# Vision-tower kernel: key weights moved into the moving tile, six-term x blocks for all heads, an earlier x load, new slot numbers

## The edit

The weights of the unit matmuls no longer hold keys but parts of x, so that they serve all eight heads. The key weights `wk`, split in three bfloat16 parts, stand in rows 0 to 95 of the moving tile `flat`, written once in the prologue (`weigh`, `fill`). A block has 16 columns of x and six terms (x1, x2, x1, x2, x1, x3), hence 96 rows; a unit has four matmuls of 256 columns in place of two of 512. The per-batch multiplication by `wk` and the splitting of its 512 columns go; the parts of x are made once for each pair (128 columns). A batch needs four transposes and one copy of 96x512 to `kT`, in place of sixteen and two of 96x1024. The x load of a pair is issued after the fourth group of units of an iteration, for the pair three ahead, in place of at the start of an iteration for the pair two ahead. 57 units in place of 56 are shared. The `memset` of `spare` becomes a semaphore increment. The matmuls for q can lie in two slots and the five of the experts' output too; the slots of most side tasks are renumbered.

```diff
+BLOCK = 16
+BLOCKS = LAT // BLOCK
+TERMS = 6
+ROWS = TERMS * BLOCK
...
-SHARED = [(0, 2, 4, 6), (0, 2, 4, 6), (1, 4, 7), (1, 3, 5), (0, 2, 4, 6), (0, 2, 4, 6), (0, 2, 4, 6), (0, 2, 4, 6),
-          (0, 2, 4, 6), (0, 2, 4, 6), (0, 4), (1, 3, 5), (0, 2, 4), (0, 2, 4, 6), (0, 3, 6), (1, 3, 5)]
+SHARED = [(0, 2, 4, 6), (0, 2, 4, 6), (1, 3, 5), (0, 2, 4, 6), (0, 2, 4, 6), (0, 2, 4, 6), (1, 3, 5), (0, 2, 4, 6),
+          (0, 2, 4, 6), (0, 2, 4, 6), (0, 4), (2, 4, 6), (0, 2, 4, 6), (0, 2, 4, 6), (0, 3, 6), (0, 2, 4)]
...
-LAST_AFTER = 18
+LAST_AFTER = 17
...
-K_POOL = Steps("k rest1 part3")
-K_ACT = Steps("part1 part2 kTa kTb")
-K_PE = Steps("kTa kTb")
+X_POOL = Steps("rest1 part3")
+X_ACT = Steps("part1 part2")
+K_ACT = Steps("kT")
+K_PE = Steps("kT")
...
-KQ_AT = dict(k=0, part1=7, rest1=5, part2=20, part3=17, kTa=25, kTb=30, q=13, qpart1=13, qrest1=13, qpart2=27,
-             qpart3=34)
-AT_AT = dict(vf=0, vb=8, exp=16, exp_len=9, rden=24, scale=30, scale_len=11, turna=41, turnb=44, pv=47, pv_len=7,
-             half=52, sum=53, tanh=54, gate=57)
+KQ_AT = dict(kT=21, q=13, q_len=1, qpart1=12, qrest1=13, qpart2=28, qpart3=29)
+AT_AT = dict(vf=0, vb=7, v_len=0, turn_len=0, exp=20, exp_len=7, rden=27, scale=30, scale_len=12, turna=42, turnb=44,
+             pv=47, pv_len=7, half=53, sum=54, tanh=55, gate=56)
 SECOND = 66
-EX_AT = dict(fan=60, h2=60, rstd=56, x=68, turn=70, route=76, pick=75, turnoh=81, hida=84, hidb=86, out=89, back=99)
-NORM_AT = dict(stat=0, rstd=11, x=18, turn=27, hx=73)
-HAND_AT = dict(xT=9, hx=60)
-TOK_AT = dict(copy=5, a=9, conv1=20, len1=22, b=44, conv2=54, len2=11, c=68, conv3=78, len3=29, d=108, turn=120,
-              out=124, root=0, gap=7)
+EX_AT = dict(fan=59, h2=60, rstd=59, x=63, turn=69, route=75, pick=75, turnoh=81, hida=84, hidb=86, hid_len=0, out=90,
+             out_len=1, back=98)
+NORM_AT = dict(stat=2, rstd=7, x=18, turn=24, part1=22, rest1=22, part2=25, part3=24, hx=80)
+HAND_AT = dict(xT=8, hx=58)
+TOK_AT = dict(copy=3, a=9, conv1=20, len1=22, b=43, conv2=53, len2=12, c=67, conv3=75, len3=34, d=110, turn=121,
+              out=126, root=0, gap=7)
...
-        k = sb("k", [T, HEADS, 2, 32])
-        kparts = sb("kparts", [T, HEADS, 2, 3, 32], BF16)
-        kT = sb("kT", [T, 2, HEADS, 2, T], BF16)
+        xrest = sb("xrest", [T, 2 * LAT])
+        xparts = sb("xparts", [T, 2 * BLOCKS, TERMS, BLOCK], BF16)
+        kT = sb("kT", [T, 2, BLOCKS, T], BF16)
+        wparts = sb("wparts", [T, 3, HW], BF16)
+        wrest = sb("wrest", [T, HW])
+        wpick = sb("wpick", [T, HW])
+        pattern = sb("pattern", [T, HEADS, BLOCKS, BLOCK], BF16)
...
-        psU = ctx.enter_context(nc.psum_tensor("psU", [T, PLACES, 2, SB, 32], F32))
+        psU = ctx.enter_context(nc.psum_tensor("psU", [T, PLACES, BLOCKS, SB, BLOCK], F32))
...
             def prologue():
                 load_x(1)
+                load_x(2)
 
                 sp.wait_ge(queries_pool, Q_POOL.after(0, "qpart3"))
                 for half in range(HALVES):
                     load_flat(0, half)
 
-            def iteration(i, late=True, tokens=True, ahead=True):
-                if tokens:
-                    load_x(i + 2)
+            def iteration(i, late=True, more=True, ahead=True):
                 for j in range(4 * CHUNKS):
                     half = j + HALVES
                     if half < 4 * CHUNKS or ahead:
                         sp.wait_ge(made, SLOTS * i + 4 * (j + 1))
                         load_flat(half // (2 * CHUNKS) % 2, half % (2 * CHUNKS))
+                    if j == 3 and more:
+                        load_x(i + 3)
...
-                for hf in range(2):
-                    lo = hd % 4 * LAT + hf * 32
-                    mm = nc.tensor.matmul(psU[:, slot % PLACES, hf], kT[0:99, b, hd, hf, :],
-                                          flat[0:99, half % HALVES, :, lo:lo + 32], start=True, stop=True)
+                for m in range(BLOCKS):
+                    lo = hd % 4 * LAT + m * BLOCK
+                    mm = nc.tensor.matmul(psU[:, slot % PLACES, m], kT[0:ROWS + 3, b, m, :],
+                                          flat[0:ROWS + 3, half % HALVES, :, lo:lo + BLOCK], start=True, stop=True)
...
-                for n, name in enumerate(("kTa", "kTb")):
-                    if slot == KQ_AT[name]:
-                        take_bank(keys_act, K_ACT.after(g, name))
-                        pe.wait_ge(keys_pool, K_POOL.after(g, "part3"))
-                        for m in range(8):
-                            mm = nc.tensor.transpose(
-                                psZb[0:96, m * T:m * T + T],
-                                kparts[:, 4 * n + m // 2, m % 2, :, :].rearrange("p a w -> p (a w)"), ident_b[:, :])
-                        mm.then_inc(keys_pe, 1)
-                if slot == KQ_AT["q"]:
-                    take_bank(queries_dve, Q_DVE.after(g, "qrest1"))
-                    pe.wait_ge(norm_act, NORM_ACT.after(p, "turned"))
-                    nc.tensor.matmul(psZ[:, :], x1T[0:65, b * T:b * T + T], wqv[0:65, 0:HW],
-                                     start=True, stop=True).then_inc(queries_pe, 1)
+                if slot == KQ_AT["kT"]:
+                    take_bank(keys_act, K_ACT.after(g, "kT"))
+                    pe.wait_ge(parts_pool, X_POOL.after(p, "part3"))
+                    for m in range(BLOCKS):
+                        mm = nc.tensor.transpose(
+                            psZb[0:ROWS, m * T:m * T + T],
+                            xparts[:, BLOCKS * b + m, :, :].rearrange("p a w -> p (a w)"), ident_b[:, :])
+                    mm.then_inc(keys_pe, 1)
+                for m in spread(slot, KQ_AT["q"], KQ_AT["q_len"], 2):
+                    if m == 0:
+                        take_bank(queries_dve, Q_DVE.after(g, "qrest1"))
+                        pe.wait_ge(norm_act, NORM_ACT.after(p, "turned"))
+                    mm = nc.tensor.matmul(psZ[:, m * HALF:m * HALF + HALF], x1T[0:65, b * T:b * T + T],
+                                          wqv[0:65, m * HALF:m * HALF + HALF], start=True, stop=True)
+                    if m == 1:
+                        mm.then_inc(queries_pe, 1)
...
-                nc.scalar.activation(absd[:, c % GROUPS, :, u], psU[:, slot % PLACES], ACT.Abs).then_inc(a_abs, 1)
+                nc.scalar.activation(absd[:, c % GROUPS, :, u],
+                                     psU[:, slot % PLACES].rearrange("p (n a) s w -> p n (a s w)", n=2), ACT.Abs).then_inc(a_abs, 1)
...
+                xs = x1[:, :, :].rearrange("p b (m w) -> p (b m) w", w=BLOCK).unsqueeze(2)
+                rs = xrest[:, :].rearrange("p (m w) -> p m w", w=BLOCK).unsqueeze(2)
+                if slot == NORM_AT["part1"]:
+                    act.wait_ge(norm_act, NORM_ACT.after(p, "x1"))
+                    if not (isinstance(p, int) and p == 0):
+                        act.wait_ge(keys_pe, K_PE.after(2 * p - 1, "kT"))
+                    nc.scalar.activation(xparts[:, :, 0:5:2, :], xs.broadcast_to([T, 2 * BLOCKS, 3, BLOCK]),
+                                         ACT.Copy).then_inc(parts_act, 1)
+                if slot == NORM_AT["part2"]:
+                    act.wait_ge(parts_pool, X_POOL.after(p, "rest1"))
+                    nc.scalar.activation(xparts[:, :, 1:4:2, :], rs.broadcast_to([T, 2 * BLOCKS, 2, BLOCK]),
+                                         ACT.Copy).then_inc(parts_act, 1)
...
-                if slot == KQ_AT["part1"]:
-                    act.wait_ge(keys_pool, K_POOL.after(g, "k"))
-                    nc.scalar.activation(kparts[:, :, :, 0, :], k[:, :, :, :], ACT.Copy).then_inc(keys_act, 1)
-                if slot == KQ_AT["part2"]:
-                    act.wait_ge(keys_pool, K_POOL.after(g, "rest1"))
-                    nc.scalar.activation(kparts[:, :, :, 1, :], k[:, :, :, :], ACT.Copy).then_inc(keys_act, 1)
-                for n, name in enumerate(("kTa", "kTb")):
-                    if slot == KQ_AT[name] + 1:
-                        act.wait_ge(keys_pe, K_PE.after(g, name))
-
-                        if not (isinstance(p, int) and p == 0):
-                            act.wait_ge(made, SLOTS * (p - 1) + 64 * (b + 1))
-                        nc.scalar.activation(kT[0:96, b, 4 * n:4 * n + 4, :, :].rearrange("p h a t -> p (h a t)"),
-                                             psZb[0:96, 0:8 * T], ACT.Copy).then_inc(keys_act, 1)
+                if slot == KQ_AT["kT"] + 1:
+                    act.wait_ge(keys_pe, K_PE.after(g, "kT"))
+
+                    if not (isinstance(p, int) and p == 0):
+                        act.wait_ge(made, SLOTS * (p - 1) + 64 * (b + 1))
+                    nc.scalar.activation(kT[0:ROWS, b, :, :].rearrange("p m t -> p (m t)"),
+                                         psZb[0:ROWS, 0:BLOCKS * T], ACT.Copy).then_inc(keys_act, 1)
...
-                                        absd[:, c % GROUPS, 0, 0:len(heads), :, 0:WIDTH],
```

(166 more changed lines are left out.)

## The computation

```python
# h: tokenizer output, x = layernorm(h), per batch [128 tokens, 64]
v = (x @ wqv_w.T + wqv_b).reshape(b, t, 3 * 8, 64)
q, vf, vb = v[:, :, :8], v[:, :, 8:16], v[:, :, 16:]
k = x[:, :, None, :] * wk[None, None]              # 8 heads, one weight per head and column
a[b, s, t, h] = -sum_w |q[b, s, h, w] - k[b, t, h, w]| / 8
a = softmax over s of concat(a, 0)                 # then two einsums with vf and vb
y = (o * sigmoid(1.702 * o)) @ fanin_w.T + fanin_b # h + x + y goes to the expert layer
```

## Where the time went without the edit

| what | value |
|---|---|
| median of three runs | 3925.82 us |
| the profiled execution's own time | 3925.79 us |
| its span in the profile | 3923.8 us |
| TensorE busy / VectorE busy | 3487.9 us (89%) / 3383.7 us (86%) |
| ScalarE busy / GpSimd busy | 2720.3 us (69%) / 2610.8 us (67%) |
| mean granted TensorE clock | 0.928 |
| 2000 to 2120 us, of 120.00 us: TensorE, VectorE, ScalarE, GpSimd busy | 107.88, 105.29, 85.03, 81.65 us |
| the same stretch: granted clock, DMA share | 0.94, 0.67 |

### Profiler output for the unedited kernel

One profiled execution on the slowest core, in us unless ns is written; L12 is line 12 of the kernel. 1 busy time (PEld: TensorE's weight loads), 2 busy tenths in 40 slices (PEclk: granted clock), 3 DMA queues, 4 the chain that ended last, 5 costly groups with the idle time before them and its releaser, 6 DMA issues.

```text
span 3923.8 us, 62787 instructions
## 1 busy us (share of the span) xinstructions
PE 3487.9 (89%) x15200; PEld 1807.2 (46%) x15200; DVE 3383.7 (86%) x4758; ACT 2720.3 (69%) x4801; POOL 2610.8 (67%) x2340
## 2 busy tenths in 40 slices
PE   5898989999889989889998899898899988998886
PEld 4444444444445444445444454444454444544433
DVE  4988889888888888888888888888888888988995
ACT  1677667767767767677676677676776776776774
POOL 2777666766666676667666666766677666667774
PEclk8989989999999999999998999999999999999998
DMA  1767666666666666666666666666667666667774
GB/s 54 148 128 140 126 125 136 129 138 128 126 137 134 131 135 127 130 130 129 137 132 123 136 133 131 137 125 130 131 132 139 131 127 134 133 131 139 139 148 85
DMA packets 192475, 508.47 MB, mean 130 GB/s; under 512 B 67990, under 2 KB 126230, under 8 KB 155448
## 3 DMA queue, kind: packets, MB, share of 16 engines
q0 software_dynamic: 73728, 469.79, 60.6%
q1 hardware_dynamic: 118712, 38.26, 4.8%
HBM read 10.79 MB, written 2.10 MB: 3 GB/s over the span
## 4 chain that ended last, share of the span: by engine, by line
PE 60%; DVE 11%; issue 10%; ACT 8%; DMA 5%; SPq 3%; POOL 1%; ACTq 1%; DVEq 0%; POOLq 0%
PE psU L367 31%; DVE S L754 7%; PE psC L380 6%; PE psZ L460 5%; DMA xin<-in_x 4%; PE psC L388 4%; PE psC L399 3%; ACT absd L559 3%; SPq L297 3%; PE psZ L437 2%; ACT kT L632 2%; PE psZ L501 2%; PE psZ L495 2%; PE psZ L454 1%; DVE S L765 1%
## 5 line engine op out<-in xcount | busy, mean ns | idle before, releaser
L754 DVE TENSOR_REDUCE S<-psU 128x16 f32<-128x1024 f32 x2304 | 2754.9, 1216 | 364.7 <-PE psU L367 343.7
L367 PE MATMUL psU<-flat,kT 99*128 99x512 bf16 x8192 | 2437.9, 404 | 247.4 <-DVE S L754 159.3
L559 ACT ACTIVATE absd<-psU 128x1024 f32<-128x1024 f32 x1792 | 1833.1, 1023 | 691.4 <-PE psU L367 678.1
L992 POOL TENSOR_TENSOR absd<-absd 128x1024 f32<-128x1024 f32 (+4 forms) x1024 | 1742.1, 1701 | 185.7 <-DMA absd<-absd 144.9
L367 PEld LDWEIGHTS psU<-flat,kT 99*128 99x128 bf16 x8192 | 743.3, 102 | 1348.7 <-DVE S L754 558.1
L976 POOL DMA_DIRECT2D absd<-absd x512 | 452.3, 883 | 632.1 <-ACT absd L559 593.5
L380 PE MATMUL psC<-c1in,w 128*128 128x256 f32 (+1 forms) x960 | 352.7, 456 | 20.1 <-DVE c1in L795 20.1
L399 PEld LDWEIGHTS psC<-c3in,w 128*128 128x128 f32 x1280 | 245.2, 206 | 164.7 <-DVE c3in L795 56.5
L399 PE MATMUL psC<-c3in,w 128*128 128x128 f32 x1280 | 274.2, 302 | 49.4 <-DVE c3in L795 49.4
L765 DVE TENSOR_REDUCE S<-absd 128x64 f32<-128x512 f32 (+2 forms) x512 | 311.3, 608 | 7.3 <-POOL absd L992 7.3
L460 PE MATMUL psZ<-P,v 128*128 128x256 f32 x1024 | 297.6, 383 | 0.8 <-ACT P L667 0.8
(11 more groups left out here) (127 smaller groups left out, 2468.1 us busy)
## 6 DMA issues: line engine op xcount, KB each, us to landing
absd<-absd POOLq DMA_DIRECT2D x288, 1024.0 KB, 7.7
absd<-absd POOLq DMA_DIRECT2D x192, 768.0 KB, 6.6
flat<-qparts SPq DMA_DIRECT2D x3072, 8.0 KB, 3.4
absd<-absd POOLq DMA_DIRECT2D x32, 512.0 KB, 4.8
xin<-in_x SPq DMA_DIRECT2D x32, 192.0 KB, 5.5
out_h<-result SPq DMA_DIRECT2D x32, 64.0 KB, 1.7
w<-in_w SPq DMA_DIRECT2D x1, 1280.0 KB
w<-in_w SPq DMA_DIRECT2D x1, 960.0 KB, 5.3
```

The costliest lines, as they stand in the source:

```text
L367: mm = nc.tensor.matmul(psU[:, slot % PLACES, hf], kT[0:99, b, hd, hf, :], flat[0:99, half % HALVES, :, lo:lo + 32], start=True, stop=True)
L559: nc.scalar.activation(absd[:, c % GROUPS, :, u], psU[:, slot % PLACES], ACT.Abs).then_inc(a_abs, 1)
L754: nc.vector.tensor_reduce(S[:, b, hd, SB * c:SB * c + SB], psU[:, slot % PLACES].rearrange("p a s w -> p s a w"), AX.XY, ALU.add, apply_ab ...
L992: nc.gpsimd.tensor_tensor(lo, lo, hi, ALU.add).then_inc(a_tree, 1)
```

## Measured

The edit saved 7.2% of the run time.

The changed kernel took 3644.32 us, the median of three runs (3643.14 to 3645.89), against 3925.82 us before. The profiled execution's span is 3641.3 us, with a mean granted TensorE clock of 0.973 (0.928 before).

The account below looks back on a forecast made before the run. The prediction took the hand-over of three PSUM places between VectorE, TensorE and ScalarE as the bound. Gains of 2.0 + 2.4 = 4.4 us times 29, about 130 us, less about 10 for the prologue, gave 3805 us, range 3725 to 3895.

Parts of the forecast that it names:

- no engine is full: Whole loop: VectorE, TensorE and ScalarE handing three PSUM places round in fixed order bind it; VectorE busy 105.3 of 120 us.
- the loads of four matmuls a unit hide behind them: Unit matmuls on TensorE: two more weight loads per unit should be hidden, a 256-column matmul taking about 0.11 us.
- the forecast's way to slower: Unit matmuls: each of 8192 extra weight loads shows 0.06 us, about 4050 us; slower by over 0.3% had chance 0.09.
- the x load gives 2.0 us an iteration: Iteration start: the x load holds ScalarE for 2.6 us, about 2 of which reach the units.
- the key work, the unit and the memsets give half of 4.8 us: Per iteration: transposes 1.3 us, copies 2, one VectorE unit 1.2, memsets 0.3; half counted, 2.4 us.
- GpSimd's key work was off the path: Key work on GpSimd in the loop: claimed off the path, with no gain counted for it.
- slots and the choice of shared units need no term but the one unit: Loop order: only one unit less on VectorE was priced, 1.2 us an iteration before halving; renumbered slots got no term.
- prologue work costs 10 us: Prologue: weighing and filling give back about 10 us, as VectorE waits there for all weights first.

## Looking back

### Why the forecast had the direction right and less than half of the size

The main cause of the 281 us is that stalls between engines left the loop, and with them most of the time at the low TensorE clock. One iteration went from 119.7 to 109.6 us; VectorE's idle time in it from 14.6 to 6.8 us and its work from 105.1 to 102.8; the mean granted TensorE clock between 400 and 3000 us from 0.93 to 0.98. No single part of the change holds the gain. With the early x load alone the kernel took 3816.7 us; with the new key work on top of that 3791.3; with the new slots and shared units on top of both 3644.3. In another order the numbers are others: the early x load and the new slots with the old key work took 3861.7 us. By kernel, VectorE's busy share and the mean clock between 400 and 3000 us, and the time at 1.2 GHz in the whole profiled execution (from the trace's clock record; about 2 x (1 - mean clock) x span):

| kernel | us | VectorE busy | mean clock there | us at 1.2 GHz |
|---|---|---|---|---|
| before, unit matmuls cut in two | 3943.8 | 87.8% | 0.94 | 551 |
| before | 3925.8 | 87.8% | 0.93 | 564 |
| before, early x load, new slots and shared units | 3861.7 | 88.5% | 0.97 | 317 |
| before, early x load | 3816.7 | 90.8% | 0.97 | 315 |
| changed, third layernorm one slot later | 3799.7 | 89.9% | 0.95 | 423 |
| changed, old slots and shared units | 3791.3 | 91.1% | 0.97 | 307 |
| changed, late x load | 3775.7 | 90.2% | 0.95 | 438 |
| changed, old shared units | 3744.7 | 92.3% | 0.98 | 254 |
| changed, softmax four slots earlier | 3649.7 | 93.6% | 0.98 | 206 |
| changed | 3644.3 | 93.8% | 0.98 | 201 |

The last column bounds what the clock itself can hold. TensorE does half as much in a microsecond at 1.2 GHz, so 363 us less of it are worth at most 182 of the 281 us; the other 100 us or more are waits and work (an estimate from the two rows). In the same way the clock can hold at most 53 of the 147 us between old and new slots and shared units (3791.3 and 3644.3), 27 of the 100 us of the old shared units alone, 111 of the 155 us of the one layernorm and 118 of the 131 us of the late x load.

The forecast's steps, one by one:

- That no engine is full and the loop is bound by the hand-over of three PSUM places: right. The large terms are waits; work on VectorE is 2.3 of the 10.1 us.
- That the loads of four matmuls a unit hide behind them: right. With the unit matmuls of the kernel before cut in two and nothing else, the time rose by 20 us, ratio 1.0056 [1.0035, 1.0076]; the forecast's way to slower had priced this at some 245 us.
- That the x load gives 2.0 us an iteration, less than the 2.6 that ScalarE waited: mis-sized. Moved alone in the kernel before it gave 3.7 us an iteration; put back alone in the changed kernel it cost 4.5 (131 us over 29 iterations). The forecast took the wait only and left out what followed: behind it the granted clock was 0.50 for 5 us, which the trace before showed.
- That the key work, the unit and the memsets give half of 4.8 us: with the old slots and shared units the key work and the memsets gave 0.9 us an iteration (25 us over 29), where the forecast's half of these terms, without the unit, is 1.8. So they were sized about twice too large for that place.
- That GpSimd's key work was off the path: right in the kernel before, where TensorE waited for it 0.7 us in all. It came onto the path when the new slots were tried with the old key work: 60.9 us.
- That slots and the choice of shared units need no term but the one unit: this is the step that failed, and it is the largest miss. The forecast priced only the unit, at half of 1.2 us an iteration, some 17 us. Going back to the old slots and shared units costs 147 us, to the old shared units alone 100, and putting the third layernorm alone one slot later costs 155. These overlap and don't add up.
- That prologue work costs 10 us: right in kind and near in size. The first unit's matmul starts at 96.6 us in place of 89.5.

What stays open: within these bounds, how much is waits and how much clock. They come together in most traces here, and no run held one of them fixed. Why the pattern of shared units gives 61 us more than its count is open too. The changed kernel also keeps one stretch of low clock in an iteration (0.68 from 2081 to 2086 us, shown below).

### What to carry to other kernels

In a program of fixed order in which several engines pass a few buffers round, price a change of order by the stalls in one iteration, and each stall with the stretch behind it in which TensorE's clock is low; the busiest engine's share in the middle of the run (87.8 to 93.8% here) followed the time only roughly: 90.8% went with 3816.7 us and 90.2% with 3775.7. The mean clock did so even less, 0.97 with times from 3791 to 3862 us. Put the producer of an operand at least one slot of buffer work ahead of the matmul that needs it, and don't let two side tasks of one engine meet in a slot: one slot number that broke both rules at once cost 155 us on 3644. A slot table is good only for the work that it was made for (the new slots and shared units gained 147 us with the new key work and lost 45 with the old), so test a part of such a change in both directions before giving it a value.

### What the runs showed of the hardware

The granted clock fell with no gap on TensorE over 1.5 us ahead of it. In the kernel before (busy us of TensorE, its weight loads, VectorE, ScalarE and GpSimd in each stretch, with instructions, then granted clock, DMA share, GB/s):

```profile
2058.00:2063.00 5.00, 3.99 (x17) 1.12 (x16) 4.69 (x10) 4.65 (x9) 4.84 (x5) 1.00 0.95 189
2063.00:2068.00 5.00, 3.81 (x16) 1.54 (x16) 4.57 (x11) 4.33 (x6) 4.69 (x5) 1.00 0.82 163
2068.00:2073.00 5.00, 4.52 (x11) 2.62 (x12) 3.05 (x5) 0.69 (x2) 4.21 (x4) 0.53 0.81 162
```

TensorE was busy for 3.8 to 4.0 of 5 us, the longest wait there was 1.46 us (for `c3in`, at 2068.48), and the clock went to 0.53. The changed kernel has stretches of the same or less busy time at 1.00 throughout (3.19 and 3.84 of 5 us one after the other from 2061 to 2071 us, 3.97 from 2131 to 2136), and one behind which the clock fell:

```profile
2076.00:2081.00 5.00, 3.43 (x24) 1.86 (x23) 5.00 (x7) 3.27 (x6) 2.13 (x5) 0.98 1.02 199
2081.00:2086.00 5.00, 5.00 (x26) 3.35 (x27) 3.58 (x7) 2.93 (x9) 3.60 (x2) 0.68 1.09 199
```

So the busy time of a stretch alone doesn't tell here whether the clock falls behind it. The Trainium skill ("TensorE: Matmul & The Clock Gate", "A second HAM failure mode: psum-queue depth-cycling") tells of a kernel that cycled through PSUM banks and whose small gaps let the clock swing between its two levels; the trace before agrees in kind: three places in PSUM, waits of at most 1.46 us, and a clock that falls to 0.53 and returns to 1.00.

Weight loads of 99x128 bfloat16 hide behind matmuls of 256 columns on the same rows of the array: in the changed kernel four matmuls, each with a load of its own, end 0.61 us after the first starts, and twelve take 1.48 us, so they end 0.11 us apart ((1.48 - 0.61) / 8), and 256 / 2.4 GHz is 0.107 us:

```profile
2072.05 1.48 PE L387 MATMUL psU<-flat,kT 99*128 99x256 bf16 x12
...
2078.36 0.61 PE L387 MATMUL psU<-flat,kT 99*128 99x256 bf16 x4 [0.16 <-ACT absd L587]
```
